# Three edge stages written out in full, and destination scores read at an address from a register

**Profile.** One profiled execution on the slowest core, in us unless ns is written; L12 is line 12 of the kernel. 1 busy time (PEld: TensorE's weight loads), 2 busy tenths in 40 slices (PEclk: granted clock), 3 DMA queues, 4 the chain that ended last, 5 costly groups with the idle time before them and its releaser, 6 DMA issues. The chain is left out here.

```text
span 4743.0 us, 101691 instructions
## 1 busy us (share of the span) xinstructions
PE 3426.6 (72%) x21623; PEld 2624.8 (55%) x21623; DVE 3079.6 (65%) x7561; ACT 2503.6 (53%) x7826; POOL 2990.3 (63%) x3072
## 2 busy tenths in 40 slices
PE   1699999999999997556666666666466666666660
PEld 0488888888888876444444444443244444444440
DVE  4877777777777765556555565558565555655569
ACT  1487887888878852244444444444244444444442
POOL 2166666666666630377777777765677777777746
PEclk7899999999999998777676777768777777777775
DMA  3322222222222222355555555542454555555525
GB/s 108 124 84 83 84 82 84 83 83 83 83 84 82 84 74 86 113 152 138 132 134 139 139 137 134 133 116 80 136 146 128 139 139 139 140 133 134 139 80 158
DMA packets 386755, 539.24 MB, mean 114 GB/s; under 512 B 199134, under 2 KB 273305, under 8 KB 386548
## 3 DMA queue, kind: packets, MB, share of 16 engines
q0 software_dynamic: 136768, 380.16, 29.1%
q1 hardware_dynamic: 242760, 150.76, 11.6%
q10 hardware_dynamic: 7020, 6.40, 0.4%
HBM read 489.95 MB, written 41.38 MB: 112 GB/s over the span
## 5 line engine op out<-in xcount | busy, mean ns | idle before, releaser
L1119 POOL DMA_INDIRECT arena<-h_rows,idx x1856 | 1869.6, 1007 | 823.6 <-issue 530.4
L1289 PE MATMUL ps<-arena,z 128*128 128x264 f32 x3712 | 1393.5, 517 | 317.5 <-DVE arena L1398 312.2
L709 ACT ACTIVATE arena<-arena 128x128 f32<-128x128 f32 x3712 | 1133.1, 389 | 235.4 <-DVE arena L803 235.3
L634 POOL DMA_INDIRECT arena<-y_rows,idx x928 | 880.4, 949 | 576.3 <-DVE arena L819 352.1
L1289 PEld LDWEIGHTS ps<-arena,z 128*128 128x128 f32 x3712 | 836.7, 248 | 577.5 <-issue 400.9
L765 PEld LDWEIGHTS ps<-arena 128*128 128x128 f32 x5568 | 768.9, 192 | 48.1
L765 PE MATMUL ps<-arena 128*128 128x128 f32 x5568 | 772.3, 275 | 0.0
L1186 ACT ACTIVATE z<-iota,dst_x 128x128 f32<-128x128 f32 x1856 | 642.5, 393 | 94.4 <-ACT z L1194 2.8
L1398 DVE TENSOR_TENSOR arena<-arena,z 128x520 f32<-128x520 f32 x928 | 639.2, 689 | 70.4 <-issue 70.3
L1406 DVE TENSOR_TENSOR z<-ps,z 128x264 f32 x928 | 401.1, 432 | 385.3 <-PE ps L1289 346.2
L762 PE MATMUL ps<-arena 128*128 128x256 f32 x1856 | 602.4, 406 | 15.9 <-ACT arena L709 15.8
(11 more groups left out here) (230 smaller groups left out, 3261.6 us busy)
## 6 DMA issues: line engine op xcount, KB each, us to landing
z<-lo_rows SPq DMA_DIRECT2D x116, 512.0 KB
arena<-h_rows,idx POOLq DMA_INDIRECT x1856
arena<-y_rows,idx POOLq DMA_INDIRECT x928, 2.8
z<-z SPq DMA_DIRECT2D x928, 6.0 KB
z<-seg_rows SPq DMA_DIRECT2D x232, 64.0 KB
h_rows<-arena SPq DMA_DIRECT2D x98, 132.0 KB, 1.7
arena<-h_rows SPq DMA_DIRECT2D x98, 132.0 KB, 2.3
res_rows<-z SPq DMA_DIRECT2D x98, 128.0 KB, 1.7
```

The costliest lines, as they stand in the source:

```text
L634: pool.indirect_dma_start(out=s.ring[:, r, 0:width], out_offset=None, in_=table, in_offset=bass.IndirectOffsetOnAxis(ap=s.idx[:, u, n:n + ...
L709: last = nc.scalar.activation(sel[:, b, k, c, :], eq[:, b, k, :], ACT.Copy, scale=s.edge_x[:, c, slot])
L1119: pool.indirect_dma_start(out=ring[:, u * SCORED + n, :], out_offset=None, in_=h_rows, in_offset=bass.IndirectOffsetOnAxis(ap=s.idx[:, u, ...
L1289: last = t.matmul(ps[:, bank[q % 4], 0:ROW], sel[:, q % SELS, k, :], ring[:, u * SCORED + 2 * q + k, :], start=(k == 0), stop=(k == 1))
```

**Starting point.**

| what | before |
|---|---|
| median of 3 runs | 4748.1 us (4745.92 to 4753.42) |
| profiled execution, own time | 4744.89 us |
| its span | 4743.0 us |
| TensorE busy | 3426.6 us (72%) |
| VectorE busy | 3079.6 us (65%) |
| GpSimd busy | 2990.3 us (63%) |
| ScalarE busy | 2503.6 us (53%) |
| granted TensorE clock, mean | 0.824 |

**Reference program.**

```python
h = (x @ W).reshape(n, HEADS, HID)
a_s = jnp.einsum('nhc,hc->nh', h, att_src)
a_d = jnp.einsum('nhc,hc->nh', h, att_dst)
e = jax.nn.leaky_relu(a_s[src] + a_d[dst], NEG_SLOPE)
m = jax.ops.segment_max(e, dst, num_segments=n)
ex = jnp.exp(e - m[dst])
denom = jax.ops.segment_sum(ex, dst, num_segments=n)
alpha = ex / denom[dst]
msg = h[src] * alpha[:, :, None]
out = jax.ops.segment_sum(msg, dst, num_segments=n)
```

**Modification.**

`run_all` is a plain host-side loop: it emits the body once for each group with an integer index, so that addresses and the values waited for are constants. It takes the place of `run_tiles` on every engine of the three edge stages. The table, its 16 DMAs a group and its semaphores go. TensorE loads the block's number itself, once for each pair, and the six matmuls of the pair read the scores at an address formed from that register. SyncE no longer waits for `look_ok`.

```diff
+def run_all(n, unroll, body):
+
+    for k in range(n):
+        body(k, k % unroll)
...
-            run_tiles(pool, SCORED_GROUPS, 2, gather)
+            run_all(SCORED_GROUPS, 2, gather)
...
             def load(g, u):
-                if isinstance(g, int) and g == 0:
-                    sp.wait_ge(parts_ok, 1)
-                if not peeled(g, 2):
-                    sp.wait_ge(look_ok, (g - 1) * STEPS_IN)
-                for t in range(STEPS_IN):
-                    block = sp.value_load(s.blk[0:1, bass.ds(g * SCORED + 2 * t, 1)], min_val=0, max_val=BLOCKS - 1)
-                    sp.dma_start(table[:, u, t, :], parts_flat[:, bass.ds(block * (8 * PARTS), 8 * PARTS)]).then_inc(table_in[u], 16)
...
         def _(pe):
             t = nc.tensor
+            pe.wait_ge(parts_ok, 1)

             def look_up(g, u, q):
+                pair = g * STEPS_IN + q
                 i = q // (HALF // 2)
+                block = pe.value_load(s.blk[0:1, bass.ds(pair * 2, 1)], min_val=0, max_val=BLOCKS - 1)
                 pe.wait_ge(hot_ok, g * 2 + i + 1)
-                if q == 0:
-                    pe.wait_ge(table_in[u], (g - u) * (8 * STEPS_IN) + 16 * STEPS_IN)
...
-                        last = t.matmul(looked[:, :, n], hot[:, i, e:e + P], table[:, u, q, 8 * w:8 * w + 8],
+                        last = t.matmul(looked[:, :, n], hot[:, i, e:e + P], parts_flat[:, bass.ds(block * (8 * PARTS) + 8 * w, 8)],
```

More of the change, by code:

```diff
@@ L635, in half @@
                                     in_offset=bass.IndirectOffsetOnAxis(ap=s.idx[:, u, n:n + 1], axis=0)).then_inc(got[r][0], 16)
-    run_tiles(pool, GROUPS, 2, half)
+    run_all(GROUPS, 2, half)
 def landed(eng, got, g, n):
@@ L723, in _ @@
             silu(0, 0)
-            run_tiles(act, GROUPS - 1, 2, group)
+            run_all(GROUPS - 1, 2, group)
             group(GROUPS - 1, tail, True)
@@ L785, in _ @@
             first(0, 0, 0)
-            run_tiles(pe, GROUPS - 1, 2, group)
+            run_all(GROUPS - 1, 2, group)
             group(GROUPS - 1, tail, True)
@@ L841, in _ @@
             select(0, 0, 0)
-            run_tiles(dve, GROUPS - 1, 2, group)
+            run_all(GROUPS - 1, 2, group)
             group(GROUPS - 1, tail, True)
@@ L1067, in gat_edges @@
         ("abs_ok", "sel_ok", "msg_ok", "agg_ok", "z_ok", "dve_step", "up_ok"))
-    seg_in, lin_in, lo_in, table_in = ([s.sem(n) for _ in range(2)] for n in ("seg_in", "lin_in", "lo_in", "table_in"))
+    seg_in, lin_in, lo_in = ([s.sem(n) for _ in range(2)] for n in ("seg_in", "lin_in", "lo_in"))
     turns = [(SCORED_GROUPS + 1 - u) // 2 for u in range(2)]
@@ L1086, in gat_edges @@
     parts_flat = parts.rearrange("p k q n -> p (k q n)")
-    table = part(STEPS_IN * 8 * PARTS, BF16).rearrange("p (u t n) -> p u t n", u=2, t=STEPS_IN)
     rest = part(BLOCKS * 8).rearrange("p (k n) -> p k n", n=8)
@@ L1146, in load @@
                 sp.dma_start(lin[:, u, :, :].rearrange("p t n -> p (t n)"), s.line_rows[bass.ds(g, 1), :]).then_inc(lin_in[u], 16)
-            run_tiles(sp, SCORED_GROUPS, 2, load)
+            run_all(SCORED_GROUPS, 2, load)
         @block.scalar
@@ L1225, in _ @@
             falls(0, 0)
-            run_tiles(act, last_group - 2, 2, group)
+            run_all(last_group - 2, 2, group)
             group(last_group - 2, (last_group - 2) % 2, more=True)
@@ L1313, in _ @@
             maxima(0)
-            run_tiles(pe, last_group, 2, group)
+            run_all(last_group, 2, group)
             group(last_group, last_group % 2, True)
@@ L1438, in _ @@
                 piece(0, 0)
-            run_tiles(dve, last_group, 2, group)
+            run_all(last_group, 2, group)
             group(last_group, last_group % 2, True)
```

**Outcome.** Run time went down by 0.62%.

The kernel after takes 4720.9 us (median of 8 runs, 4712.0 to 4727.6), the kernel before 4748.5 us in the same rounds. The ratio is 0.9938, with a 95% interval of 0.9927 to 0.9949: faster by 0.6%.

What follows compares the result with a forecast made beforehand. GpSimd's gathers were taken to bound the attention edge stages and TensorE the convolution's, which gains nothing. From 4748 us, 30 us for the removed table copies gave 4718, near 4720 us, with register loads absorbed by slack; range 4650 to 4880 us.

Steps and rivals of the forecast that it cites:

- The limits: GpSimd's gathers pace the attention edge stages, 1.31 us each with the gap; TensorE never waits in the convolution's, so no gain.
- Writing the loop out does not shorten it: Attention edge stages: GpSimd's gap between gathers is 0.30 us both in a written-out group and in the loop.
- The copies are part of the interfering traffic, about 30 us: Attention gathers: the 928 table copies cause a quarter to a third of the gathers' excess; removing them returns about 30 us.
- The bound: Attention gathers: 0.057 us excess over undisturbed ones, times 1856, is 106 us, the most less interference could return.
- The slack for the register loads: ScalarE's 7.0 us wait a group for gathers absorbs TensorE's added register loads, up to 0.44 us for each of 16 look-ups.
- the upper bound from SyncE's queue: Load and address cost up to 0.83 us a look-up, from SyncE's 20.36 us for 16 copies against 0.44 us a plain issue.
- The way to the other side: TensorE's register loads, none hidden, add 6.3 us a group, about 5110 us; half hidden, about no change; chance of slower 0.33.

**Why the prediction was right in its number and wrong in its reason.**

**Main cause.** The kernel is 0.6% faster (4720.9 against 4748.5 us) because the loops of VectorE and TensorE in the attention edge stages are written out. With these two loops alone written out, and the table and every other loop kept, the kernel took 4722.2 us against 4749.4 us. With everything written out and the table kept it took 4719.7 us against 4753.6 us, the whole gain. The time came out of the gathers of GpSimd, which set the pace: 1007 ns each before, 994 ns after, 25.5 us over 1856 of them. They are long where they meet VectorE's multiplies: a gather that starts under one ends 0.82 us after the multiply's end (511 of 516 before). Beyond an undisturbed 0.946 us each, the gathers so held took 87.9 us in all before and 72.3 us after; the gathers beside other VectorE instructions that work in SBUF alone, scans among them, give most of the other 9.9 us (25.9 and 16.0 us). With the two loops alone written out these sums were 81.4 and 17.7 us. The idle time before the gathers stayed the same (823.6 and 822.3 us), so the loops did not cost time by making GpSimd wait. That these two loops matter is shown. That it is the pause of VectorE and TensorE at each turn, 2.65 to 3.42 us 24 times, and not the register arithmetic that goes with a loop, is the likely reading; no run separates the two.

**The limits: right.** That the attention stages go at GpSimd's pace, and that the convolution's edge stage gives nothing, both held. The convolution's most frequent matmul has 0.0 us of idle time before it in both kernels, and its first and last weight loads moved by the same 1.8 to 1.9 us (228.9 to 1738.9 us before, 227.1 to 1737.0 us after). With VectorE's multiplies cut from 128x520 to 128x8 elements, which leaves the messages without their weights, the gathers lost 87.9 of the 98.0 us between the spans: what shortens the gathers shortens the kernel.

**"Writing the loop out does not shorten it": wrong step.** The prediction compared GpSimd's gap of 0.30 us inside and outside its loop, found no difference, and gave the written-out loops nothing. The gap is indeed the same, and with GpSimd's loop alone written out the kernel stayed at 4751.3 us against 4749.4 us. But only GpSimd's loop was looked at. VectorE's multiplies had 70.3 us of idle time at 37 places, up to 3.4 us, which waited for nothing that the profile shows. TensorE's sums waited with them. That was in the page's own groups of the kernel before, and it sat on the engine whose instructions set how long GpSimd's gathers are. The Trainium skill, "Runtime: NRT & Kernel Launch", section "Instruction fetch mechanics", says that a taken branch to a page outside the instruction window has to fetch it before going on, and that this makes runtime control flow costly. The pause of 2.76 us at the turn and its absence in the written-out kernels agree with that; that the pause is a fetch, no run here shows.

**"The copies are part of the interfering traffic, about 30 us": wrong step.** The bound was sound: 0.057 us over 1856 gathers, 106 us. With VectorE's multiplies cut to 128x8 the gathers gave back 87.9 us of it; that this kernel as a whole took 106 us less (4647.6 against 4753.6 us) matches the bound by chance: of the 98.0 us between the spans 10.1 us lie outside the gathers, and 26.0 us of the gathers' excess stayed. But the cause was named without a row that showed it. With the 928 copies put back, unread, into the kernel after, it took 4721.3 us and the gathers 996 ns; the copies are worth nothing that can be measured. That 30 us was also what the loops brought is chance. A count of the long gathers against VectorE's multiplies, both in the same timeline, would have told it beforehand.

**The slack for the register loads: it absorbed them, but not the slack that was counted.** ScalarE's wait for a group's gathers was said to absorb additions up to 7 us. With everything written out and the table kept it is 10.6 us in the median group, and 3.0 us in the kernel after. So 16 register look-ups, with all that came with them, took 7.6 us a group, 0.47 us each (6.7 and 0.42 us by the means, which the first groups of the stages distort), against the 0.83 us that was the upper bound from SyncE's queue. All of it was hidden in the kernel after, because writing out the loops had raised the slack to 10.6 us. The slack of the looped kernel, 7.5 us on average and 3.6 to 5.9 us in 24 groups, would not have held it.

**The way to the other side: real, and held off by the other half of the change.** With the register look-ups and the loops kept, the kernel took 4837.2 us against 4753.6 us, 1.8% slower. ScalarE then waited for the gathers in 7 groups of 58: in the others the slack was gone. Of the 91.0 us between the spans (4834.0 and 4743.0 us), 42.6 us are idle time of GpSimd before its gathers, which now waited for TensorE up to 2.0 us at a time, 19.8 us are longer gathers (1018 ns each), and the rest lies after the last gathers of the two stages. TensorE's granted clock was 0.68 in a stretch where it was 0.73 before. How the loss divides among the loads, the pauses and the clock was not measured. The prediction had warned of this end with some 5110 us and had half of the load's cost hidden for no change; it counted the pause neither as a cost in the loops nor as slack that writing out gives back. So the two halves of the change are not worth the same: written out alone is the gain, register look-ups alone are a loss, and together the second adds nothing measurable (4719.7 us without it, 4720.9 us with it, ratios to the kernel before 0.9937 and 0.9938).

**What stays open.** Why writing out the two loops leaves less of VectorE's instructions for the gathers to sit out. Right after a turn the gathers are not shorter (1.061 us before, 1.082 us with the two loops out), so it isn't simply a burst after the pause. In the kernel after as many gathers find a multiply running 0.2 us after their start as before (412 and 398), but the meeting costs less (1.122 against 1.166 us), so the new rhythm is not the same with register look-ups as without. TensorE's sums also got shorter, 517 ns a matmul before and 479 ns with the two loops out, with the mean granted clock at 0.824 and 0.838; whether this shifts VectorE's steps against the gathers was not tested.

**What to carry to other kernels.**

Look for idle time that waits for nothing at the turn of every engine's loop, not only of the engine that sets the pace: here the loops of VectorE and TensorE, with a pause of 2.65 to 3.42 us in every second group, cost 0.6% although neither engine was the limit. When an operation of the limiting engine is sometimes long, find in the timeline what runs beside the long ones before naming a cause; a mean excess tells only how much there is to win. And a cost that hides in slack has to be judged with the slack that the rest of the change leaves: the same register loads cost nothing in the written-out kernel, with 10.6 us of slack a group, and were part of a loss of 1.8% in the looped one, with 3.6 to 5.9 us in 24 groups.

**What the runs showed of the hardware that was not expected.**

- A float32 multiply of VectorE with both inputs in SBUF (128x520, 689 ns) lengthens an indirect gather of GpSimd that starts beside it: 1.166 us on average where one was running 0.2 us after the gather's start, 0.965 us elsewhere. A gather that starts under such a multiply ends 0.82 us after the multiply's end, whatever was left of the multiply (511 of 516 gathers within 0.015 us). With the multiply cut to 164 ns the mean gather went from 1007 to 960 ns. Beside an add that reads one input from PSUM a gather took 0.946 to 0.954 us.
- At the turn of a hardware loop whose body holds two long groups, VectorE paused for 2.65 to 3.42 us, 24 times. The Trainium skill, "Advanced Engine Details and Errata", section "Control Flow Timing", gives about 51 ns for an unconditional branch and about 108 ns for one that compares. The shortest of these pauses is over twenty times either figure, so a branch by these figures doesn't account for them; what does, no run here shows. GpSimd's loop turned within its usual gap of 0.30 us (no gap between gathers in the loop was over 0.32 us), and so did not pause.
- 928 copies of 6 KB, 133,000 small packets in all, beside the gathers changed their mean by 2 ns.
